# Eight-batch decoder layer on one core: the scan's sums written time-major by transposes, and four additions moved from VectorE to TensorE

## The chip, the cores and the metric

One core of one Trainium2 chip. The time is device microseconds of one execution; a run's state and its granted TensorE clock are given with it. TensorE's clock has two levels, 1.2 and 2.4 GHz; a granted clock of 1.00 is 2.4 GHz throughout.

## What is computed

Input x is 8 batches of 256 tokens with 256 features, and a context of the same shape. Each token goes through a Mamba block, cross-attention with a feed-forward part, and a mixture of 160 experts with 8 chosen per token and one shared expert. A norm without scale follows each of the three.

```python
xz = x @ in_proj_w.T; x_in, z = split(xz)                      # 512 + 512 channels
u = silu(conv4(x_in) + conv_b)
dt, B, C = split(u @ x_proj_w.T); delta = softplus(dt @ dt_proj_w.T + b)
h_t = h_{t-1} * exp(delta_t * A) + (delta_t * u_t) * B_t        # 512 channels x 16 states
y = sum_n h[n] * C[n] + u * D;  y = y * silu(z)
x1 = layernorm(x + y @ out_proj_w.T)
attn = softmax(q k.T / 16) @ (ctx Wv + bv) @ Wo + bo
x2a = layernorm(x1 + 2 ctx + attn) * g1 + b1
x2 = layernorm(x1 + layernorm(x2a + relu(x2a W1 + b1) W2 + b2) * g2 + b)
out = layernorm(x2 + sum of the 8 chosen experts + shared(x2))
```

## The kernel before

Everything is fp32, 128 partitions wide, with the five engines programmed separately and joined by semaphores. The front part is a software pipeline over batches: `turn(s, p)` handles, on every engine, the scan of batch s together with the projections of batch s+1 and s+2, the first norm and the attention of batch s-1, the feed-forward part of s-2, and the router and scatters of s-3 and s-4. Its instruction order is written out by hand in each engine's `turn`, and every engine executes its own list in order. A turn has s from -2 to 7; `tail()` finishes the last batches. Then the experts' stage runs over blocks of 128 rows, and a last stage adds up and writes the output.

The scan of a batch has 16 tiles t, tile t being channel chunk c = t // 4 (128 channels on the partitions) and state group gr = t % 4 (four states by 256 times in the free dimension). For each tile ScalarE writes exp(delta A) into a PSUM tile DA (`decay`, L722 and L725), GpSimd writes delta u B into `inf` (`inflow`, L462), VectorE scans (`scan`, L1668) and multiplies with C into `hb` (`outflow`, L1675), and TensorE adds the four states up in the bank Y by four products with the identity (`sum_`, L1123), 16 products per chunk. The buffers hold two DA tiles, three `inf` and four `hb`, so decay t waits for outflow t-2, inflow t for scan t-2 having started, outflow t for sum t-4.

After each chunk's four sums VectorE runs `y`: Y = u D + Y (L1681), then u = Y silu(z) (L1684), with channels on the partitions; `out_proj` (L1135) uses u as the stationary operand. z comes from `in_proj` (L1087), channels on the partitions, and is copied by ScalarE (`z_in`, L674).

Other additions on VectorE: `v_` adds the values' bias between scan 12 and outflow 12 (L1690), `ln0` adds the residual (L1704), `ln2` adds base2 (L1729), `shared_out` adds x2 to the shared expert's output between scan 0 and outflow 0 (L1753) and the result is stored by the SP queue. Statistics follow with bn_stats (L1694) and bn_aggr (L1698), GpSimd takes the root (`ln_root`, L468 to L473), ScalarE normalises in place (L769). GpSimd's list also has the affine parts and 16 indirect scatters a turn (L515) from turn 4 on; in turn 3 it has the eight of batch 0 alone.

Of the kernel before, what the change touches and what calls it, by code (L numbers as in the profile page):

```python
# [80 lines left out]
def decoder_kernel(nc, a, out):  # L81
    ctx = ExitStack()
    with ctx:
# [24 lines left out]
        b_dt = sb("b_dt", [P, NC])  # L108
        a_neg = sb("a_neg", [P, NC, NS])
# [43 lines left out]
        k_scaled = sig("k_scaled")  # L153
# [21 lines left out]
        y_du = sig("y_du", NC)  # L175
# [4 lines left out]
        out_f, r0_d = sig("out_f"), sig("r0_d")  # L180
# [6 lines left out]
        ff_f, ff_c = sig("ff_f"), sig("ff_c")  # L187
# [52 lines left out]
        acc = sb("acc", [P, QT, D])  # L240
# [35 lines left out]
        full, used = xin[:, 0, 0:NE], xin[:, 1, 0:1]  # L276

# [151 lines left out]
        def front_gpsimd(pool):  # L429
# [65 lines left out]
            def base2_(b):  # L495
                pool.wait_ge(aff1_d.sem, aff1_d.at(b, 2))
                if ff_c.at(b - 1, 1, True):
                    pool.wait_ge(ff_c.sem, ff_c.at(b - 1, 1))
# [151 lines left out]
        def front_scalar(act):  # L650
# [19 lines left out]
            def z_in(b, p, f):  # L670
                if f == 0 and y_d.at(b - 2, NC, True):
                    act.wait_ge(y_d.sem, y_d.at(b - 2, NC))
# [40 lines left out]
            def decay(b, p, t):  # L713
                gr, c = t % NG, t // NG
                if t == 0:
                    act.wait_ge(dl_d.sem, dl_d.at(b, 1))
                    if isinstance(b, int) and b == 0:
                        act.wait_ge(k_scaled.sem, 2)
# [7 lines left out]
                ins.then_inc(decay_d.sem, 1)  # L726

# [38 lines left out]
            def normalise(b, i, src):  # L766
                act.wait_ge(root_d[i].sem, root_d[i].at(b, 4))
                for q in range(QT):
                    ins = s.activation(src[:, q, :], src[:, q, :], ACT.Identity, bias=off[:, i, q:q + 1], scale=rs[:, i, q:q + 1])  # L769
                ins.then_inc(norm_d[i].sem, 1)  # L770
# [8 lines left out]
            def shared(b):  # L779
                act.wait_ge(sh_f.sem, sh_f.at(b, 1))  # L780
                act.wait_ge(ranked.sem, ranked.at(b, 1))
                s.activation(hth, QA[:, 0:T], ACT.Tanh, scale=0.5).then_inc(sh_c.sem, 1)

# [26 lines left out]
            def first_batch():  # L810
# [29 lines left out]
                s.activation(sz[0][:, :, :], sz[0][:, :, :], ACT.Silu).then_inc(gate_d.sem, 1)  # L840

            first_batch()
            def turn(s, p):
                if exists(s) and s > 0:
                    decay(s, p, 1)
                    decay(s, p, 2)
# [33 lines left out]
                if exists(s - 1):  # L880
                    normalise(s - 1, 0, x1[1 - p])
# [31 lines left out]
                if exists(s):  # L913
                    k_(s)
                    decay(s, p, 12)
                    decay(s, p, 13)
                if exists(s - 2):
                    normalise(s - 2, 2, x2[p])
                if exists(s + 2) and s > -2:
                    x_in(s + 2, 0)  # L920
                if s == -1:
# [3 lines left out]
                if exists(s - 2):  # L925
                    normalise(s - 2, 3, x2[p])
# [4 lines left out]
                if exists(s - 1):  # L931
                    normalise(s - 1, 1, x2a)
# [91 lines left out]
            def tail():  # L1024
                chosen_exp(L5)
# [1554 lines left out]
```

## Time and profile before

| | |
|---|---|
| median of 3 runs | 1104.54 us (1101.55 to 1105.68) |
| the profiled execution | 1106.44 us, its span 1104.7 us |
| mean granted clock | 0.951 |
| TensorE busy | 955.0 us (86%), 4878 records |
| VectorE busy | 838.1 us (76%), 1640 |
| ScalarE busy | 631.5 us (57%), 1560 |
| GpSimd busy | 746.9 us (68%), 648 |

The page gives shares over the whole span. The front part runs from 0 to about 753 us, with the first scan at 43 us and the last at 650 us; the experts' stage runs from about 757 us. A turn is told by its scans. Columns of a timeline row are: start, duration of the group, engine, line, operation, output and inputs, count, and in brackets the idle time before it and who ended it.

### The profile page before, as it was taken

The page shows a single profiled execution, that of the slowest core. Times are in us where ns is not written, and L with a number is a line of the kernel's source. Part 1 is how long each engine was busy: PE and PEld are TensorE (multiplying, and loading weights), DVE is VectorE, ACT ScalarE, POOL GpSimd, SP SyncE. Part 2 cuts the span into 40 slices and gives each one's busy share as a digit, 9 for nine tenths or more (in the row PEclk, how much of TensorE's full clock was granted, in tenths as well). Part 3 has the DMA queues.
Part 4 walks back from the last instruction along what each step waited for, and adds up shares of the span by engine and source line. Part 5 has one row for each costly group of instructions (what it writes and reads, how often), then busy time and mean ns, then how long its engine had stood idle before and what let it go on. Part 6 is the DMA issues. An engine that isn't in the chain of part 4 may idle for free. (4 is left out here: it accounts for less than half of the span.)

```text
span 1104.7 us, 17544 instructions
## 1 busy us (share of the span) xinstructions
PE 955.0 (86%) x4878; PEld 799.0 (72%) x4878; DVE 838.1 (76%) x1640; ACT 631.5 (57%) x1560; POOL 746.9 (68%) x648
## 2 busy tenths in 40 slices
PE   6698979999999999999988989705999899999386
PEld 4476758788888888888866877605878787788264
DVE  0669999999999999999999984663655555555277
ACT  4776686785875876866855543403645455555200
POOL 1444585757679889888988886563777777777500
PEclk9698999999999999999989989967999999999799
DMA  7472764835115224224143112438998989988486
GB/s 241 172 244 91 233 197 153 262 106 172 41 35 179 77 64 150 72 96 142 39 142 96 43 61 74 160 111 273 328 305 261 293 287 284 295 277 258 157 341 265
DMA packets 118252, 195.46 MB, mean 177 GB/s; under 512 B 17476, under 2 KB 83170, under 8 KB 115714
## 3 DMA queue, kind: packets, MB, share of 16 engines
q1 hardware_dynamic: 79682, 134.54, 37.8%
q0 software_dynamic: 16512, 35.19, 8.7%
q10 hardware_dynamic: 21952, 24.51, 6.9%
q8 instruction: 42, 0.69, 0.3%
q14 instruction: 64, 0.52, 0.2%
HBM read 155.21 MB, written 75.64 MB: 209 GB/s over the span
## 5 line engine op out<-in xcount | busy, mean ns | idle before, releaser
L462 POOL TENSOR_TENSOR inf_all<-bc_all,du 128x1024 f32<-128x1024 f32 x128 | 300.6, 2367 | 97.0 <-DVEq L1666 48.5
L1668 DVE TENSOR_TENSOR_SCAN DA<-DA,inf_all 128x1024 f32<-128x1024 f32 x128 | 293.1, 2290 | 15.6 <-ACT DA L725 12.7
L2223 POOL DMA_INDIRECT yp_dram<-u,sz x216 | 212.9, 986 | 79.3 <-issue 41.7
L1123 PE MATMUL Y<-hb_all,ident 128*128 128x256 f32 x1024 | 247.3, 389 | 12.5 <-DVE u L1684 12.5
L1123 PEld LDWEIGHTS Y<-hb_all,ident 128*128 128x128 f32 x1024 | 197.2, 195 | 44.8 <-DVE u L1684 16.4
L725 ACT ACTIVATE DA<-dl,a_neg 128x255 f32<-128x255 f32 x512 | 211.9, 461 | 0.2
L2290 ACT ACTIVATE u<-DA,sz 128x256 f32<-128x256 f32 x216 | 102.6, 475 | 112.6 <-DMA yp_dram<-u,sz 79.6
L1675 DVE TENSOR_TENSOR hb_all<-DA,bc_all 128x1024 f32<-128x1024 f32 x128 | 155.8, 1218 | 8.2 <-DVE DA L1668 1.0
L2258 PE MATMUL DA<-hb_all,sz 128*128 128x256 f32 x432 | 136.6, 398 | 18.8 <-ACT sz L2283 17.7
L2251 PE MATMUL DA<-sz,hb_all 128*128 128x128 f32 x864 | 132.9, 277 | 2.9 <-issue 2.9
L2251 PEld LDWEIGHTS DA<-sz,hb_all 128*128 128x128 f32 x864 | 114.3, 193 | 3.7 <-issue 3.3
L2390 DVE COPY sz<-QA 128x256 f32<-128x256 f32 x108 | 45.8, 424 | 89.4 <-PE QA L2242 86.1
L515 POOL DMA_INDIRECT xe_dram<-x2e,ad_i x80 | 86.3, 1078 | 18.3 <-issue 17.1
L2258 PEld LDWEIGHTS DA<-hb_all,sz 128*128 128x128 f32 x432 | 65.5, 191 | 30.0 <-ACT sz L2283 28.4
L722 ACT ACTIVATE DA<-zeros 128x4 f32<-128x4 f32 x128 | 22.4, 175 | 104.3 <-DVE hb_all L1675 101.4
L2283 ACT ACTIVATE sz<-DA 128x128 f32<-128x128 f32 x216 | 59.1, 273 | 36.2 <-PE DA L2251 24.5
L1087 PE MATMUL PB<-xt,w_in 128*128 128x256 f32 x224 | 57.5, 402 | 16.8 <-DMA xt<-in_xT 9.5
L2242 PE MATMUL PB<-ident,inf_all 128*128 128x128 f32 x216 | 41.8, 276 | 34.8 <-DMA inf_all<-xe_dram 34.8
L2390 DVE COPY sz<-PB 128x256 f32<-128x256 f32 x108 | 45.8, 424 | 25.8 <-PE PB L2242 25.3
L2242 PEld LDWEIGHTS PB<-ident,inf_all 128*128 128x128 f32 x216 | 30.7, 143 | 45.8 <-DMA inf_all<-xe_dram 35.2
L1087 PEld LDWEIGHTS PB<-xt,w_in 128*128 128x128 f32 x224 | 43.8, 200 | 27.2 <-DMA xt<-in_xT 9.9
L1096 PE MATMUL PB<-xin,w_tap 128*128 128x256 f32 x224 | 51.1, 380 | 2.7 <-ACT du L667 2.0
(460 smaller groups left out, 1589.3 us busy)
## 6 DMA issues: line engine op xcount, KB each, us to landing
hb_all<-in_w_moe SPq DMA_DIRECT2D x216, 256.0 KB
bc_all<-bc_dram SPq DMA_DIRECT2D x32, 1024.0 KB, 5.9
inf_all<-xe_dram SPq DMA_DIRECT2D x216, 140.0 KB
bc_all<-yp_dram SPq DMA_DIRECT2D x16, 1024.0 KB, 6.9
xe_dram<-zeros ACTq DMA_DIRECT2D x2, 7420.0 KB, 26.0
xe_dram<-zeros ACTq DMA_DIRECT2D x1, 7560.0 KB, 27.1
yp_dram<-u,sz POOLq DMA_INDIRECT x216
xt<-in_xT SPq DMA_DIRECT2D x8, 256.0 KB, 5.8
```

The costliest lines, as they stand in the source:

```text
L462: g.tensor_tensor(inf[(b * NTAU + t) % NI][:, :, :], bc[gr][:, 0, :, :], du[p][:, c, :].unsqueeze(1).to_broadcast([P, SG, T]), ALU.mult).t ...
L515: g.indirect_dma_start(xe_dram, bass.IndirectOffsetOnAxis(ap=ad_i[b % 2][:, q, k:k + 1], axis=0), x2e[p][:, q, :].bitcast(I32), None).then ...
L725: ins = s.activation(da[:, n, 1:T], dl[p][:, c, 1:T], ACT.Exp, scale=a_neg[:, c, st:st + 1])
L1087: ins = mm(pair(PB)[:, i, :], w_in[:, k, c * P:(c + 1) * P], xt[:, k, :], start=k == 0, stop=k == KD - 1)
L1123: ins = mm(Y[:, 0:T], ident[:, :], hb[t % NH][:, n, :], start=gr == 0 and n == 0, stop=gr == NG - 1 and n == SG - 1, skip_group_check=True)
L1668: v.tensor_tensor_scan(da[:, :], da[:, :], inf[(b * NTAU + t) % NI][:, :, :].rearrange("p n t -> p (n t)"), 0.0, ALU.mult, ALU.add).then_i ...
L1675: v.tensor_tensor(hb[t % NH][:, :, :], states(DA[t % NDA]), bc[t % NG][:, 1, :, :], ALU.mult).then_inc(outflow_d.sem, 1)
L2223: g.indirect_dma_start(yp_dram, bass.IndirectOffsetOnAxis(ap=pid[:, half * UNROLL + s_:half * UNROLL + s_ + 1], axis=0), ys[s_][:, :], Non ...
L2251: ins = mm(UP[s_ % 2][:, 0:P], wt[s_][:, k * INTER:(k + 1) * INTER], xgT[s_ % 2][:, k, :], start=k == 0, stop=k == KD - 1)
L2258: mm(DN[s_ % 2][:, 0:D], h1[s_ % 2][:, :], wt[s_][:, KD * INTER:], start=True, stop=True).then_inc(dn_f.sem, 1)
L2290: s.activation(ys[s_][:, :], DN[s_ % 2][:, 0:D], ACT.Identity, scale=both[:, s_, 0:1]).then_inc(dn_c.sem, 1)
L2390: v.tensor_copy(xgT[s_ % 2][:, :, :], XT[s_ % 2][:, 0:KD * P].rearrange("p (k t) -> p k t", k=KD)).then_inc(xgT_c.sem, 1)
```

## The change

The sums of the scan are written time-major. Each 128x128 half of a state is the stationary operand of a transpose that accumulates in `YT`, a view of the bank Y with times on the partitions (two halves of 128 times by 128 channels). u D is added by a product of u with a diagonal matrix `d_tap` that ScalarE makes at the start (`skip_`). z is projected time-major too, with xt as the stationary operand and 512 channels moving, so the gate `gated` (a view of `sz`) is time-major, and `y` is one product by VectorE. The gated rows are turned back by transposes (`gated_turned`, two per batch of four transposes each, into QF and QA; for the last batch the second into DA1[0]) and copied into u by ScalarE (`gated_out`).

The residual, base2 and x2 are added by one 512-column product with the identity at the start of `out_proj`, `ffn2` and `shared_out`; the values' bias by a product with the identity in `v_`. Statistics read the PSUM banks; ScalarE's `normalise` of norms 0 and 2 reads the bank and writes the SBUF tile. ScalarE copies the values and the shared expert's sum out. `acc` becomes the same memory as `base2`, so that `base2_` on GpSimd also waits for the store of the batch before. In TensorE's order the sum of tile 1 and the turned rows of batch s-1 come ahead of `out_proj`.

```diff
             def in_proj(b, f):
+                if f < 2: ...
+                else:
                     for k in range(KD):
+                        ins = mm(PB[:, :], xt[:, k, rows_half(f - 2)], w_in[:, k, DI:], start=k == 0, stop=k == KD - 1)
+            def skip_(b, p, c):
+                if y_d.at(b, c, True):
+                    pe.wait_ge(y_d.sem, y_d.at(b, c))
+                else:
+                    pe.wait_ge(a_exp.sem, 2)
+                for q in range(QT):
+                    mm(YT[:, q, :], u[p][:, c, rows_half(q)], d_tap[:, c, :], start=q == 0, stop=False, skip_group_check=True)
             def sum_(b, t):
                 for n in range(SG):
-                    ins = mm(Y[:, 0:T], ident[:, :], hb[t % NH][:, n, :],
-                             start=gr == 0 and n == 0, stop=gr == NG - 1 and n == SG - 1, skip_group_check=True)
+                    for q in range(QT):
+                        ins = mm(YT[:, q, :], hb[t % NH][:, n, rows_half(q)], ident[:, :], is_transpose=True,
+                                 start=False, stop=gr == NG - 1 and n == SG - 1, skip_group_check=True)
+            def gated_turned(b, p, half, bank):
+                if half == 0:
+                    pe.wait_ge(y_d.sem, y_d.at(b, 2))
+                    if norm_d[2].at(b - 2, 1, True):
+                        pe.wait_ge(norm_d[2].sem, norm_d[2].at(b - 2, 1))
+                elif b == L7: ...
+                else:
+                    pe.wait_ge(y_d.sem, y_d.at(b, NC)) ...
+                for i in range(2):
+                    c = 2 * half + i
+                    for q in range(QT):
+                        ins = tr(pair(bank)[:, i, rows_half(q)], gated[p][:, q, c * P:(c + 1) * P], ident[:, :])
+                ins.then_inc(gT_f.sem, 1)
             def out_proj(b, p):
+                pe.wait_ge(gT_c.sem, gT_c.at(b, 2))
+                pe.wait_ge(res_in.sem, res_in.at(b, 16))
+                mm(QA[:, :], ident[:, :], x1[p][:, :, :].rearrange("p q d -> p (q d)"), start=True, stop=False, skip_group_check=True)
             def v_(b):
                 for q in range(QT):
+                    mm(pair(PB)[:, q, :], ident[:, :], rows[:, BV, :], start=True, stop=False)
             def y(b, p, c):
-                v.scalar_tensor_tensor(Y[:, 0:T], u[p][:, c, :], d_par[:, c:c + 1], Y[:, 0:T],
-                                       ALU.mult, ALU.add).then_inc(y_du.sem, 1)
-                dve.wait_ge(y_du.sem, y_du.at(b, c + 1))
-                v.tensor_tensor(u[p][:, c, :], Y[:, 0:T], sz[p][:, c, :], ALU.mult).then_inc(y_d.sem, 1)
+                at = slice(c * P, (c + 1) * P)
+                v.tensor_tensor(gated[p][:, :, at], YT, gated[p][:, :, at], ALU.mult).then_inc(y_d.sem, 1)
```

ScalarE's new functions and their places in its `turn`:

```diff
+            def gated_out(b, p, half, bank):
+                act.wait_ge(gT_f.sem, gT_f.at(b, half + 1))
+                s.activation(u[p][:, 2 * half:2 * half + 2, :], pair(bank), ACT.Copy).then_inc(gT_c.sem, 1)
+            def shared_out(b):
+                act.wait_ge(so_f.sem, so_f.at(b, 1)) ...
+                s.activation(acc[:, :, :], pair(QA), ACT.Copy).then_inc(acc_d.sem, 1)
                     decay(s, p, 1)
+                if exists(s - 3):
+                    shared_out(s - 3)
                     decay(s, p, 2)
                     ...
                     conv_out(s + 1, 1 - p, 1)
+                if exists(s - 1):
+                    gated_out(s - 1, 1 - p, 1, QA)
                     decay(s, p, 3)
                     ...
                     decay(s, p, 12)
+                    copy_out(s, v_f, PB, vv, v_c)
                     decay(s, p, 13)
                     ...
                     x_in(s + 2, 0)
+                if exists(s):
+                    gated_out(s, p, 0, QF)
                     decay(s, p, 14)
```

TensorE's `turn`: `gated_turned(s-1, .., 1, QA)`, `skip_(s, p, 0)`, `sum_(s, 0)`, `sum_(s, 1)`, then `out_proj(s-1)` and `in_proj(s+1, 3)`; `skip_` before sums 4, 8 and 12; `gated_turned(s, p, 0, QF)` after `in_proj(s+2, 1)` and before `skip_(s, p, 3)`. In the tail `gated_turned(L7, 1, 1, DA1[0])` follows `ffn1_6(0)`, and ScalarE's `gated_out` of it follows `chosen_exp(L5)`.

## Rows read from the trace of the kernel before

**Rows 1.** Windows of three turns: busy PE, PEld, DVE, ACT, POOL; clock; DMA share; GB/s.

```profile
43.00:118.00 75.00, 67.36 (x272) 53.02 (x272) 62.81 (x44) 51.80 (x114) 39.17 (x17) 0.90 0.45 147
343.70:422.30 78.60, 77.74 (x367) 65.47 (x365) 76.56 (x97) 57.28 (x136) 68.92 (x56) 1.00 0.31 103
579.50:653.00 73.50, 64.44 (x286) 54.01 (x285) 70.50 (x91) 38.50 (x104) 66.04 (x57) 0.93 0.20 67
```

**Rows 2.** Waits, 420 to 500 us: who, for whom, us in total, times, longest.

```profile
POOL ve L468 <- DVE mv L1698: 4.8, 3, 3.5
POOL xe_dram L515 <- issue: 3.6, 16, 0.3
```

**Rows 3.** Timeline of VectorE in a full turn: scans, outflows and additions.

```profile
414.50 2.29 DVE L1668 TENSOR_TENSOR_SCAN DA<-DA,inf_all 128x1024 f32<-128x1024 f32 x1
...
422.31 2.29 DVE L1668 TENSOR_TENSOR_SCAN DA<-DA,inf_all 128x1024 f32<-128x1024 f32 x1
424.51 0.67 DVE L1753 TENSOR_TENSOR acc<-QA,x2e 128x512 f32<-128x512 f32 x1
425.10 1.21 DVE L1675 TENSOR_TENSOR hb_all<-DA,bc_all 128x1024 f32<-128x1024 f32 x1
...
429.48 0.47 DVE L1681 SCALAR_TENSOR_TENSOR Y<-u,d_par,Y 128x256 f32<-128x256 f32 x1
429.98 0.42 DVE L1684 TENSOR_TENSOR u<-Y,sz 128x256 f32<-128x256 f32 x1
430.32 1.21 DVE L1675 TENSOR_TENSOR hb_all<-DA,bc_all 128x1024 f32<-128x1024 f32 x1
...
440.90 0.67 DVE L1704 TENSOR_TENSOR x<-QA,x 128x512 f32<-128x512 f32 x1
441.60 0.75 DVE L1694 BATCH_NORM_STATS2 stats<-x 128x6 f32<-128x256 f32 x2
...
458.86 2.29 DVE L1668 TENSOR_TENSOR_SCAN DA<-DA,inf_all 128x1024 f32<-128x1024 f32 x1
461.25 1.23 DVE L1675 TENSOR_TENSOR hb_all<-DA,bc_all 128x1024 f32<-128x1024 f32 x1
...
466.30 2.29 DVE L1668 TENSOR_TENSOR_SCAN DA<-DA,inf_all 128x1024 f32<-128x1024 f32 x1
```

**Rows 4.** Timeline of GpSimd in the same turn.

```profile
401.12 0.23 POOL L468 TENSOR_SCALAR ve<-mv 128x2 f32<-128x2 f32 x1 [3.50 <-DVE mv L1698]
...
411.95 6.99 POOL L462 TENSOR_TENSOR inf_all<-bc_all,du 128x1024 f32<-128x1024 f32 x3
...
442.95 0.23 POOL L468 TENSOR_SCALAR ve<-mv 128x2 f32<-128x2 f32 x1 [1.10 <-DVE mv L1698]
...
463.72 2.37 POOL L462 TENSOR_TENSOR inf_all<-bc_all,du 128x1024 f32<-128x1024 f32 x1
```

**Rows 5.** Timeline of TensorE: two sums and what follows; four transposes and their follower.

```profile
402.06 3.62 PE L1123 MATMUL Y<-hb_all,ident 128*128 128x256 f32 x16
405.51 1.89 PE L1087 MATMUL PB<-xt,w_in 128*128 128x256 f32 x8
...
412.93 0.60 PE L1141 MATMUL QF<-ident,x2e 128*128 128x128 f32 x4
413.37 3.62 PE L1096 MATMUL PB<-xin,w_tap 128*128 128x256 f32 x16
```

**Rows 6.** A sum after a wait in the last turn: timeline of TensorE, window of clock.

```profile
642.68 3.78 PE L1123 MATMUL Y<-hb_all,ident 128*128 128x256 f32 x8 [3.78 <-DVE u L1684]
...
640.00:652.00 12.00, 9.32 (x34) 7.92 (x35) 11.25 (x13) 4.46 (x10) 11.08 (x14) 0.72 0.21 73
```

**Rows 7.** Diagonal copies by ScalarE (groups by shape), VectorE's timeline in the first turn.

```profile
L807 ACT ACTIVATE w_tap<-ident,w_conv 128x128 f32<-128x128 f32 x16 | 4.8, 386 | 0.0
...
65.27 2.30 DVE L1668 TENSOR_TENSOR_SCAN DA<-DA,inf_all 128x1024 f32<-128x1024 f32 x1 [8.05 <-ACT DA L725]
```

**Rows 8.** VectorE's timeline in the tail, the first norm of the last batch.

```profile
659.88 0.78 DVE L1935 TENSOR_TENSOR x<-DA,x 128x256 f32<-128x256 f32 x2 [0.81 <-PE DA L1453]
```

More of the change, by code:

```diff
@@ L239, in decoder_kernel @@
         hs = sb("hs", [P, T])
-        acc = sb("acc", [P, QT, D])
+        acc = base2
         stats = sb("stats", [P, 4, QT, 6])
@@ L276, in decoder_kernel @@
         full, used = xin[:, 0, 0:NE], xin[:, 1, 0:1]
+        YT = Y[:, 0:T].rearrange("p (q d) -> p q d", q=QT)
+        gated = [t[:, :, :].rearrange("p c t -> p (c t)").rearrange("p (q d) -> p q d", q=QT) for t in sz]
         def pair(bank):
@@ L840, in first_batch @@
                 s.activation(sz[0][:, :, :], sz[0][:, :, :], ACT.Silu).then_inc(gate_d.sem, 1)
+                for c in range(NC):
+                    ins = s.activation(d_tap[:, c, :], ident[:, :], ACT.Copy, scale=d_par[:, c:c + 1])
+                ins.then_inc(a_exp.sem, 1)
             first_batch()
@@ L1083, in in_proj @@
                     pe.wait_ge(proj_c.sem, proj_c.at(b, f if f < 2 else f + 2))
-                for i in range(2):
-                    c = 2 * f + i
+                if f < 2:
+                    for i in range(2):
+                        c = 2 * f + i
+                        for k in range(KD):
+                            ins = mm(pair(PB)[:, i, :], w_in[:, k, c * P:(c + 1) * P], xt[:, k, :],
+                                     start=k == 0, stop=k == KD - 1)
+                else:
                     for k in range(KD):
-                        ins = mm(pair(PB)[:, i, :], w_in[:, k, c * P:(c + 1) * P], xt[:, k, :],
-                                 start=k == 0, stop=k == KD - 1)
+                        ins = mm(PB[:, :], xt[:, k, rows_half(f - 2)], w_in[:, k, DI:], start=k == 0, stop=k == KD - 1)
                 ins.then_inc(proj_f.sem, 1)
@@ L1235, in ffn2 @@
                     q, k = n // KF, n % KF
-                    ins = mm(pair(QF)[:, q, :], hT[:, k, q * P:(q + 1) * P], w_2[:, k, :], start=k == 0, stop=k == KF - 1)
+                    if n == 0:
+                        pe.wait_ge(aff1_d.sem, aff1_d.at(b, 3))
+                        mm(QF[:, :], ident[:, :], base2[:, :, :].rearrange("p q d -> p (q d)"), start=True, stop=False, skip_group_check=True)
+                    ins = mm(pair(QF)[:, q, :], hT[:, k, q * P:(q + 1) * P], w_2[:, k, :], start=False, stop=k == KF - 1, skip_group_check=True)
                 if q == QT - 1 and k == KF - 1:
@@ L1347, in first_batch @@
                     pe.wait_ge(proj_c.sem, f + 5)
-                    projected(FB[1 - f], f + 2)
+                    for k in range(KD):
+                        ins = mm(FB[1 - f][:, :], xt[:, k, rows_half(f)], w_in[:, k, DI:], start=k == 0, stop=k == KD - 1)
+                    ins.then_inc(proj_f.sem, 1)
             first_batch()
@@ L1384, in turn @@
                 if exists(s):
+                    skip_(s, p, 1)
                     sum_(s, 4)
```

111 lines of the change are left out of this document (54 added, 57 removed).

## Prediction

> **What bounds the kernel now.** I read the busy time by turn first. In a full turn (343.7 to 422.3 us) TensorE is busy 77.7 of 78.6 us and VectorE 76.6, GpSimd 68.9, ScalarE 57.3 [rows 1]. Two engines look full, so the waits decide. VectorE has no wait in the answer for 344 to 500 us. GpSimd has two kinds: 4.8 us in 80 us for VectorE's statistics, and 3.6 us before its scatters that nothing else can use [rows 2]. The timeline of VectorE shows its instructions end to end, and the timeline of TensorE too. TensorE however works on things that were ready long ago: the pair of sums that it starts at 402.06 [rows 5] is that of tiles 9 and 10, and its like one turn of 78.6 us on would start at 480.7, while scan 10 there starts at 466.30 [rows 3] and its outflow is done some 4 us later: 10 us old. So TensorE follows with a lag that VectorE never has to wait for, and **VectorE sets the turn**, TensorE being about 1 us from doing so and GpSimd 4.8 us. Four turns are of this length; the first (43 to 118 us) and the last (579.5 to 653 us) have more slack on all engines [rows 1]. After 653 us a chain through the last batch's norms, router and scatters leads into the experts' stage, which the change does not touch and which only moves with its start.
>
> **VectorE, removed.** Prices are start to start, since neighbours overlap. A y step is now 429.48 to 430.32, 0.84 us for two instructions; the product alone takes 0.42 and its follower starts some 0.08 before its end, so 0.34 stays and 0.50 goes, four times a turn [rows 3]: 2.0 us. The time-major product has as many elements and again one operand in PSUM, so I keep its price. The first norm's addition is 440.90 to 441.60, 0.70 us; the third norm's has the same shape and is taken alike: 1.4 us. The shared expert's sum lies between scan 0 and its outflow: scan start to outflow start is 2.79 us with it (422.31 to 425.10) and 2.39 without anything between (458.86 to 461.25), so only 0.40 goes; the values' bias lies alike after scan 12: 0.8 us for both. Sum **4.2 us a turn**: 74.4 in place of 78.6. The statistics read PSUM in place of SBUF, which I cost at nothing: at 0.05 us an instruction it would be 0.2 us a turn.
>
> **TensorE.** Two sums take 402.06 to 405.51, 3.45 us for 16 records, 1.73 each (every fp32 product leaves two records). Four transposes of 128x128 fp32 take 412.93 to 413.37, 0.11 us each and one record each [rows 5]. A sum becomes eight of them, 0.88 us; 16 sums give back 16 x 0.85 = 13.6 us. No row shows a transpose that accumulates. The bounds are 0.11 us (the plain one) and 0.22 (a 256-column record, the price of now for the same elements); I take 0.11, since the operands and the mode are those of the plain one. Added: u times diag(D), 16 records of 128 columns at 0.11, 1.8 us; the residual, base2 and x2 through the identity, three products of 512 columns, each twice two records of 256, 0.86 us, so 2.6; the values' bias, four records, 0.86; eight transposes of the gated rows, 0.9. Together 6.1. TensorE's need falls by **7.5 us to about 71 us** a turn and it stops being close to the bound.
>
> **ScalarE** gets four copies of 128x512 from PSUM a turn (two gated, the values, the shared sum) at about 0.6 us, 2.4 us on top of 57.3 of 78.6: there is room, but its order matters. The values' copy stands before decay 13, which scan 13 needs 8 us later; the shared sum's stands before decay 2 and ends before the outflow that decay 2 awaits; those are free. The second gated copy stands before decay 3 behind product, transposes and in_proj: my walk through the rows' distances gives 0 to 0.4 us of late decay 3. The first stands before decay 14 and must await in_proj 1 and the transposes; in a full turn it ends where ScalarE now still waits for in_proj 0, so nothing; in the first turn, where VectorE waits more, about 0.8 us. Queued behind each such copy are the decays and the x_in, z_in and conv copies on which TensorE's projections hang. Four more diagonal copies (diag(D)) stand ahead of the first turn's work on ScalarE, at 4.8/16 = 0.3 us each [rows 7], 1.2 us; the chain from there to decay 4 is what VectorE waits 8.05 us for at 65.27 [rows 7], so it is paid in full. What the DMA queues gain in waits is a store of the shared sum that must be out before GpSimd writes base2 again: it can start at about 425 us, GpSimd writes at 438, so it is covered.
>
> **What is late next: GpSimd.** From its wait for the third norm's statistics (ended 401.12) it runs a fixed list until inflow 10 (starts 463.72, 2.37 us) with two short waits in it, 0.22 and the 1.10 ending at 442.95 [rows 4]. With VectorE earlier both vanish, and that is all that GpSimd gains: inflow 10 ends 1.3 us earlier, at 464.8. VectorE reaches scan 10 (now 466.30 [rows 3]) with v 0.4, y 4 x 0.5 less one, shared 0.4, norm 0.7, 3.0 us saved, at 463.3. Likewise inflow 14 (first of three from 411.95, 2.33 each) ends at 414.1, while scan 14 (now 414.50) would start at 413.6. So VectorE waits about 0.5 and 1.0 us a turn, and the turn is 64 us of GpSimd plus 12 of VectorE: **75.9 us, 2.7 saved in place of 4.2**. This holds where GpSimd issues all 16 scatters in a turn, from the norm of turn 3 to that of turn 6, three intervals. Before, it has eight or more scatters fewer to issue and VectorE's saving counts.
>
> **Sum.** First turn: two y to scan 10, bias and third y (which now waits for the slower sums), less 0.8 and the 1.2 of diag(D): 0.4. Second: three y more, norm, bias: 3.1. Third: 3.8. To the norm in turn 3: 3.3. Three full intervals: 8.1. To the norm in turn 7: that interval lacks the next batch's softplus, GpSimd's own 74.0 us is the longest, 1.4. From there GpSimd's list to inflow 14 carries the end: 0. After it, the last y's result goes through four transposes and a ScalarE copy before the two last output products, while VectorE waits 0.81 us for them even now [rows 8]: 0.8 us lost. Sum: 0.4 + 3.1 + 3.8 + 3.3 + 8.1 + 1.4 - 0.8 = **19.3 us**. The profiled execution took 1106.44 with a span of 1104.7; span after 1085.4, execution 1087.1. It lies 1.9 above the median of the three runs shown, 1104.54, and I predict against that median: **1085**.
>
> **Rivals.** (a) *GpSimd does not hold it back*: its instructions could shrink a little, or the order be met. Then VectorE's whole saving counts: 0.4 + 3.1 + 3.8 + 3.3 + 4 x 4.2, then 0.9 for the last bias and third y, less 0.8, is 27.5, time 1077. Against it stands the fixed list of [rows 4]. (b) *ScalarE's order takes more*: with 1 to 2 us a turn of late decay 3 or 14 in eight turns, 8 to 14 us less, time 1092 to 1099. For it: both new copies await TensorE, which awaits VectorE. Against it: ScalarE still waits for outflows before most decays. (c) *Slower: the accumulating transpose costs 0.22 us.* Then the 13.6 us do not come back and TensorE needs 77.7 + 6.1 = 84 us in a full turn: it becomes the bound, 6 us over in three turns, some 5 in the turns beside, little elsewhere, about 20 us in all, time 1125. It decides from 0.11 + 7.5/128 = 0.17 us per transpose on. (d) *The clock.* At 642.68 TensorE had waited 3.78 us, and its next eight records took 3.78 us where eight take 1.9; the stretch 640 to 652 shows a granted clock of 0.72, while full turns show 1.00 [rows 1, 6]: 1.2 GHz for a while after a wait. TensorE will now have such waits, before the sum after the third y above all. One such fall a turn costs some 2.5 us of its work, which it has. If transposes ran at 1.2 GHz throughout, they would need 13.6 us more, as in (c): 1125 again; from 15 us at half clock a turn on the change is a loss. Transposes among matmuls stand in turns with a clock of 1.00, which speaks against it, but there they are 16 in 367 records. The Trainium skill, TensorE: Matmul & The Clock Gate, Part 4 (PE-mode transpose), says that transposes do not count as work for the clock in the way matmuls do; by that rule (d) is the outcome, and no run here has a stretch that is mostly transposes. (e) *Nothing*: the saving is swallowed by a wait I have not seen, 1099 to 1110.
>
> **How the numbers follow.** Forecast (1079 to 1092) 0.56, (a) 0.13, (b) 0.13, (c) 0.04, (d) 0.06, (e) 0.08. What a measurement of this kernel can tell from no change is about 0.5%, 5.5 us. Faster by more (below 1099) is the first three less the edge of (b), 0.81; within is most of (e) and that edge, 0.08; slower is (c), (d) and the end of (e), 0.11. The range for 8 in 10 takes in (a) and (b): 1075 to 1100. The unknown costs lie inside: PSUM statistics 0.2 x 6, late decays 0 to 0.4 x 7.
>
> **What would show it.** Scan 0 to scan 0 in full turns near 76 us (74.4: rival a; over 78: c or d). VectorE waiting before scans 10 and 14 for GpSimd's inflow, about 1.5 us a turn; if ScalarE's decay is named, b. GpSimd's wait for statistics falling from 4.8 to about 2 us. Transposes of the sum starting 0.11 us apart. TensorE busy near 71 us a turn with idle stretches, and a clock a little under 1.00. The y step being one instruction of 0.42 us, scan to outflow 2.39 us. The prediction is wrong if the transposes start over 0.17 us apart, if the clock stays low over most of a turn, or if VectorE's waits in a turn are over 4 us.

## The result and the profile after

The changed kernel takes 1099.97 us (median, 1097.44 to 1102.97), the kernel before 1105.49 on the same chip (1101.55 to 1112.46). The ratio is 0.9953, with a 95% interval of 0.994 to 0.9965: 5.5 us, or 0.5%, where 19.3 us were forecast. The profiled execution took 1102.97 us, with a span of 1101.2. The page's first part:

```profile
span 1101.2 us, 17894 instructions
## 1 busy us (share of the span) xinstructions
PE 907.7 (82%) x5074; PEld 751.9 (68%) x5074; DVE 811.8 (74%) x1582; ACT 644.1 (58%) x1593; POOL 746.8 (68%) x648
```

TensorE lost 47 us of busy time and VectorE 26, and hardly any of it arrived. From scan 0 of one turn to scan 0 of the next (the last turn: scan 0 to scan 15), in us; turns 3 to 6 are the full ones:

| kernel | first scan | turn 0 | 1 | 2 | 3 | 4 | 5 | 6 | last | scan 15 |
|---|---|---|---|---|---|---|---|---|---|---|
| before | 43.1 | 74.8 | 70.3 | 77.1 | 78.5 | 78.5 | 78.6 | 78.6 | 70.5 | 650.0 |
| after | 42.1 | 76.2 | 70.0 | 75.7 | 78.5 | 78.9 | 79.0 | 79.6 | 69.7 | 649.6 |
| after, second profile | 42.3 | 72.6 | 69.9 | 75.6 | 78.6 | 78.9 | 78.9 | 79.4 | 69.7 | 646.0 |
| v_later | 42.4 | 73.4 | 69.9 | 74.3 | 75.7 | 76.8 | 76.8 | 77.6 | 68.2 | 635.1 |

The full turns, where most of the gain was due, are as long as before or longer. The window of one, and VectorE's waits in it (who, for whom, us in total, times, longest), answer to [rows 1, 2]:

```profile
342.40:421.34 78.94, 72.33 (x391) 59.45 (x391) 73.25 (x89) 58.78 (x139) 68.98 (x56) 0.98 0.30 101
```

```profile
DVE sz L1755 <- PE Y L1163: 1.4, 1, 1.4
DVE x2e L1792 <- POOL x2e L509: 1.2, 1, 1.2
DVE DA L1741 <- POOL inf_all L465: 0.8, 1, 0.8
DVE hb_all L1748 <- PE Y L1163: 0.2, 1, 0.2
```

VectorE, 3.3 us less busy than before, now waits 3.6 us where it had no wait at all. Two of the waits are in no sentence of the forecast: 1.2 us before the third norm's addition (`ln3`), for GpSimd, and 1.4 us before the last `y` of a batch, for the sum of tile 15.

**The wait before the third norm's addition.** ScalarE, GpSimd and VectorE after the second norm's statistics (start, duration, engine, line, operation, count, idle time before and who ended it):

```profile
399.84 0.60 ACT L740 ACTIVATE vv<-PB 128x512 f32<-128x512 f32 x1 [2.35 <-PE PB L1271]
...
400.43 1.66 ACT L731 ACTIVATE DA<-dl,a_neg 128x255 f32<-128x255 f32 x4
402.03 1.00 ACT L781 ACTIVATE x2e<-QF,off,rs 128x256 f32<-128x256 f32 x2
...
403.11 1.69 POOL L509 TENSOR_TENSOR x2e<-x2e,rows 128x512 f32<-128x512 f32 x1 [1.12 <-ACT x2e L781]
...
404.83 0.69 DVE L1792 TENSOR_TENSOR x2e<-x2e,x 128x512 f32<-128x512 f32 x1 [1.16 <-POOL x2e L509]
```

ScalarE idles 2.35 us for TensorE's values, copies them, and only then computes decay 13 and the normalisation. GpSimd had the root ready at 400.76 and waits 1.12 us for ScalarE, VectorE 1.16 us for GpSimd. GpSimd's product also takes longer than before, 1.69 us where it was 1.28: it starts beside VectorE's `du`, which ends at 403.67. So some 0.4 us of the 1.16 are GpSimd's own.

**The wait before the last y.** TensorE from the third gate to the sum of tile 15, and then windows of TensorE (length, its busy time and records, granted clock, DMA share, GB/s), the last one from v_later (below) with the same 30 records:

```profile
409.20 0.71 PE L1156 MATMUL Y<-d_tap,u 128*128 128x128 f32 x4 [2.80 <-DVE sz L1755]
409.75 1.04 PE L1163 MATMUL Y<-ident,hb_all 128*128 128x128 f32 x8
410.63 0.62 PE L1200 MATMUL QF<-ident,x2e 128*128 128x128 f32 x4
...
421.48 1.75 PE L1326 MATMUL QA<-x2e,ident 128*128 128x512 f32 x2 [2.46 <-DVE hs L1803]
423.02 1.91 PE L1328 MATMUL QA<-ws_d,hs 128*128 128x256 f32 x4
424.73 3.89 PE L1130 MATMUL PB<-xin,w_tap 128*128 128x256 f32 x16
428.45 1.04 PE L1163 MATMUL Y<-ident,hb_all 128*128 128x128 f32 x8
```

```profile
406.40:409.20 2.80, 0.00 (x1) 1.00 0.86 297
409.20:415.00 5.80, 5.59 (x32) 1.00 0.59 192
415.00:418.97 3.97, 3.91 (x28) 1.00 0.65 230
418.97:421.48 2.51, 0.06 (x2) 1.00 1.02 304
421.48:425.00 3.52, 3.52 (x7) 0.55 0.97 299
421.48:429.40 7.92, 7.92 (x30) 0.78 0.70 230
...
412.66:418.80 6.14, 6.14 (x30) 1.00 0.79 292
```

TensorE, no longer 10 us behind, waits 2.46 us for VectorE's `hs`, its clock falls to 0.55, and the shared expert's output, the convolution and the sum then take 7.9 us, where the same records at full clock take 6.1. The longer idle stretch before it, 2.80 us ahead of the sum after the third y, left the clock at 1.00. The rows of TensorE also show what held: a sum of eight transposes takes 409.75 to 410.63, 0.88 us, against 1.73 [rows 5].

### The profile page after: what moved, and what is told of

Read it like the earlier page. It is cut to its first block and busy times, and to the rows that moved or that the text cites. A ratio compares the mean times of both kernels' runs of the same rounds, so it can differ in the third digit from the quotient of the medians.

```text
span 1101.2 us, 17894 instructions
## 1 busy us (share of the span) xinstructions
PE 907.7 (82%) x5074; PEld 751.9 (68%) x5074; DVE 811.8 (74%) x1582; ACT 644.1 (58%) x1593; POOL 746.8 (68%) x648
## 5 line engine op out<-in xcount | busy, mean ns | idle before, releaser
L2270 POOL DMA_INDIRECT yp_dram<-u,sz x216 | 212.8, 985 | 79.6 <-issue 44.2
L2337 ACT ACTIVATE u<-DA,sz 128x256 f32<-128x256 f32 x216 | 102.4, 474 | 111.5 <-DMA yp_dram<-u,sz 82.1
L1163 PE MATMUL Y<-ident,hb_all 128*128 128x128 f32 x1024 | 134.8, 282 | 0.8 <-DVE hb_all L1748 0.8
L1163 PEld LDWEIGHTS Y<-ident,hb_all 128*128 128x128 f32 x1024 | 122.8, 147 | 8.4 <-issue 1.9
L1130 PE MATMUL PB<-xin,w_tap 128*128 128x256 f32 x224 | 55.7, 405 | 5.5 <-ACT xin L665 3.8
L1130 PEld LDWEIGHTS PB<-xin,w_tap 128*128 128x128 f32 x224 | 45.1, 205 | 14.8 <-ACT xin L665 5.0
L1288 PE MATMUL QF<-fT,w 128*128 128x256 f32 x192 | 46.6, 386 | 0.1
```

The costliest lines, as they stand in the source:

```text
L1130: ins = mm(pair(PB)[:, i, :], w_tap[:, c * TAPS + k, :], xin[:, c, k:k + T], start=k == 0, stop=k == TAPS - 1)
L1163: ins = mm(YT[:, q, :], hb[t % NH][:, n, rows_half(q)], ident[:, :], is_transpose=True, start=False, stop=gr == NG - 1 and n == SG - 1, sk ...
L2270: g.indirect_dma_start(yp_dram, bass.IndirectOffsetOnAxis(ap=pid[:, half * UNROLL + s_:half * UNROLL + s_ + 1], axis=0), ys[s_][:, :], Non ...
L2337: s.activation(ys[s_][:, :], DN[s_ % 2][:, 0:D], ACT.Identity, scale=both[:, s_, 0:1]).then_inc(dn_c.sem, 1)
```

## The experiments

Each kernel is the kernel after the change with the edit shown, unless it says otherwise.

**v_later**: ScalarE copies the values behind the normalisation.

```diff
                     decay(s, p, 12)
-                    copy_out(s, v_f, PB, vv, v_c)
                     decay(s, p, 13)
                 if exists(s - 2):
                     normalise(s - 2, 2, x2[p], pair(QF))
+                if exists(s):
+                    copy_out(s, v_f, PB, vv, v_c)
```

> ScalarE copies the values out behind the third norm's normalising, not ahead of it and decay 13. Theory A (a copy that waits for TensorE stands ahead of work that VectorE needs): in the changed kernel GpSimd waits 1.1 us for the normalised rows and VectorE 1.2 us for GpSimd's product before the next norm's residual; both waits go, inflow 14 comes 1.1 us earlier too, and each of six turns is 1.1 to 1.5 us shorter: 7 to 9 us less than the changed kernel, about 1092 us. Theory B (GpSimd's fixed list of scatters, inflows and products holds the turn, as forecast): what is saved here comes back as a wait before scans 10 and 14, the time stays within 2 us of the changed kernel's 1100.

Measured: 1089.77 us, ratio 0.9837 (0.9807 to 0.9866). Full turns of 75.7, 76.8, 76.8 and 77.6 us. In the second of them VectorE waits 0.4 us for inflow 14 and 0.2 for a sum; the wait before the last y is gone too, which this edit does not touch. TensorE's idle time before the shared expert's output is 1.62 us there in place of 2.46, and its clock 1.00.

**conv_first** (TensorE's part of the edit shown): TensorE computes the convolution and the sum of tile 15 ahead of the shared expert's output, and ScalarE's copies follow that order.

```diff
                     sum_(s - 1, 14)
-                    shared_out(s - 3, 1 - p)
                     conv_(s + 1, 1)
                     sum_(s - 1, 15)
+                    shared_out(s - 3, 1 - p)
                     in_proj(s + 1, 2)
```

> On TensorE the convolution of the next batch and sum 15 stand ahead of the shared expert's output, which waits for VectorE; on ScalarE the copy of its result stands behind the convolution's copy. Theory A: the 1.4 us that VectorE waits before the last product of a batch goes in turns 3 to 6 (and 0.2 to 0.5 us of late decay 3 with it): 5 to 7 us less than the changed kernel, about 1094 us. Theory B: returned before scan 10, within 2 us. Theory C (TensorE is short of throughput, not badly ordered): it only moves, VectorE waits for another sum by as much, within 1 us.

Measured: 1094.02 us, ratio 0.988 (0.9855 to 0.9905), full turns of 76.6, 77.2, 77.1 and 77.9. In turn 3 the wait before the last y is gone and the 1.2 us for the third norm are not. From turn 4 on TensorE reaches the values earlier against VectorE, ScalarE's copy starts 0.07 us after scan 12 (0.94 in the kernel after), and the named wait for the third norm is gone too. Part of it only changed its form: the product delta times u, which stands before the norm on VectorE, takes 2.07 to 2.28 us there and 1.84 in v_later, where it took 1.22 in the kernel after. Either move alone removed both named waits in turns 4 to 6, and together they bring no more, as the next kernel shows. So the two are linked.

**diag_early** (the four diagonal copies of D ahead of decay 0 of the first turn) and **all_three** (the three edits together).

> The four diagonal copies stand ahead of the first decay, where ScalarE is idle for 2.7 us. Theory A: the first turn's chain to decay 4 gets back their 1.26 us, and the convolution there runs at the full clock again (6.2 us back to 3.7), since the idle time of TensorE before it is 0.7 in place of 1.8 us: VectorE's wait before scan 4 falls from 10.5 to about 8 us, 2.5 to 3.5 us in all, about 1097 us. If the clock there does not depend on that idle time: 1.3 us.

> The three moves together. Theory A: they add up, as they act on three different waits: full turns of 76.0 to 76.6 us in place of 78.9, about 15 us less than the changed kernel, 1085 us. Theory B: full turns stay over 78 us with VectorE waiting for GpSimd's inflows. The forecast's bound by GpSimd's list, 75.9 us a turn, would only show here: as a wait before scan 10.

Measured: diag_early 1100.01 us, ratio 0.9925 (0.9901 to 0.9949); its interval overlaps that of the unaltered kernel. TensorE's idle time before its second projection is 0.69 us, as before the change, where the kernel after has 1.77 and in its second profile 1.52: the copies do delay that chain, by 0.8 to 1.1 us. The convolution, expected back at 3.7 us, took 5.53. all_three 1090.79 us, 0.9849 (0.9824 to 0.9874), full turns of 75.6 to 76.9, no different from v_later and short of the 1085 expected.

**v_vector**: the values' bias back on VectorE, without TensorE's product with the identity and ScalarE's copy.

```diff
             def v_(b):
                 for q in range(QT):
-                    mm(pair(PB)[:, q, :], ident[:, :], rows[:, BV, :], start=True, stop=False)
                     scan(s, 12)
+                    v_(s)
                     outflow(s, 12)
```

> The values' bias is taken back: VectorE adds it between scan 12 and outflow 12, TensorE's product with the identity and ScalarE's copy of the values are gone. My theory: the two waits of VectorE in a full turn of the kernel after the change (1.2 us for the third norm's rows, 1.4 us for the sum before the last y) are links of one loop. A late copy of the values makes the third norm late, VectorE waits, TensorE then idles 2.8 and 2.5 us, its clock falls (0.68 from 420 to 425 us), the shared expert's products, the convolution and the last sum take 7.9 us in place of 6.2, y waits, and TensorE is behind when it reaches the values again. Then this edit removes both waits and costs VectorE 0.4 us: full turns of 77.2 us (76.8 with the copy moved, plus 0.4), about 1093 where the kernel before takes 1108. Rival, each wait has its own cause in the order of the queues: the wait before the last y stays at 1.4 us, full turns of 78.6, about 1101.

Measured: 1091.12 us, ratio 0.9851 (0.9801 to 0.9902). No wait for the third norm. The wait before the last y stood in two of four turns, and this tells its cause. TensorE and the last y of two turns:

```profile
337.58 1.13 PE L1324 MATMUL QA<-x2e,ident 128*128 128x512 f32 x2 [2.00 <-DVE hs L1807]
338.54 1.88 PE L1326 MATMUL QA<-ws_d,hs 128*128 128x256 f32 x4
340.21 4.50 PE L1129 MATMUL PB<-xin,w_tap 128*128 128x256 f32 x16
...
345.70 0.42 DVE L1753 TENSOR_TENSOR sz<-Y,sz 128x256 f32<-128x256 f32 x1 [1.36 <-PE Y L1162]
...
415.35 1.13 PE L1324 MATMUL QA<-x2e,ident 128*128 128x512 f32 x2 [2.01 <-DVE hs L1807]
416.32 1.03 PE L1326 MATMUL QA<-ws_d,hs 128*128 128x256 f32 x4
417.18 3.62 PE L1129 MATMUL PB<-xin,w_tap 128*128 128x256 f32 x16
...
422.02 0.41 DVE L1753 TENSOR_TENSOR sz<-Y,sz 128x256 f32<-128x256 f32 x1
```

The same order, the same idle time of 2.00 us. Where the clock fell (0.69 over 337.44 to 340.44) y waited 1.36 us; where it stayed at 1.00 it did not wait. The two turns with the wait took 77.8 us each, the two without 75.7 and 76.8. My theory that the late third norm alone brings the other wait fell with this: the clock brings it, and the late norm only makes the idle time longer (2.46 us in turns 4 to 6 of the kernel after, where the clock fell each time, in both of its profiles; in turn 3 it fell behind 1.99). What decides between a fall and none at the same 2.00 us is not shown.

**keep_busy**: seven products of 256 columns a turn that nobody reads fill TensorE's two idle stretches.

```diff
                     gated_turned(s, p, 0, QF)
+                    pe.wait_ge(gT_c.sem, gT_c.at(s, 1))
+                    for i in range(4):
+                        mm(pair(QF)[:, i % 2, :], ident[:, :], w_in[:, 0, 0:T], start=True, stop=True)
                     skip_(s, p, 3)
...
                     sum_(s - 1, 14)
+                if exists(s + 1) and s >= 0 and exists(s - 3):
+                    pe.wait_ge(proj_c.sem, proj_c.at(s + 1, 3))
+                    for i in range(3):
+                        mm(pair(PB)[:, i % 2, :], ident[:, :], w_in[:, 0, 0:T], start=True, stop=True)
                     shared_out(s - 3, 1 - p)
```

> The kernel after the change with 7 products of 256 columns more a turn on TensorE, whose results nobody reads: four after ScalarE's copy of the first gated half (ahead of the diagonal product of chunk 3), three ahead of the shared expert's output. They fill the time in which TensorE waited 2.8 and 2.5 us, and no order and no wait of the others changes. Loop theory: the clock stays at 1.00 there, the shared expert's output, the convolution and the last sum take 6.2 us in place of 7.9, the wait before the last y falls from 1.4 to 0.2 us or less, and with TensorE earlier the wait for the third norm's rows falls too, to 0.6 or less: full turns of 77 to 77.5 us, 1092 to 1096 where the kernel before takes 1108. Rival, the orders of the queues alone: added work can't help; full turns of 78.9 or more, 1103 or more.

Measured: 1099.01 us, ratio 0.9929 (0.9904 to 0.9953). VectorE's waits in the full turn:

```profile
DVE x2e L1799 <- POOL x2e L509: 1.2, 1, 1.2
DVE DA L1748 <- POOL inf_all L465: 0.8, 1, 0.8
DVE hb_all L1755 <- PE Y L1163: 0.2, 1, 0.2
```

With useless work added turn 4 fell from 78.9 to 77.8 us: the clock is 1.00 there and the wait before the last y is gone. The wait for the third norm stayed at 1.2, against my expectation. So each of the two has a cause of its own: ScalarE's order for the norm, the clock after an idle stretch for y. The last turn became 2.0 us longer (71.7 against 69.7; its wait for the third norm is 4.5 us where it was 2.8), which takes over a third of the 5.3 us that the four full turns gained. The interval of the ratio overlaps that of the kernel after, so the turns show the gain and the whole time hardly does; 1092 to 1096 us were expected.

**port_1, port_2, port_3.** With both waits gone, v_later's turn 4 is 76.8 us, of which 0.6 are waits: 76.2, not the 74.4 of my sum. The missing 1.8 us are inside instructions. In all_three, VectorE and GpSimd:

```profile
433.74 4.67 POOL L465 TENSOR_TENSOR inf_all<-bc_all,du 128x1024 f32<-128x1024 f32 x2
...
436.72 1.72 DVE L1824 CAST x2e<-ti 128x16 f32<-128x16 uint32 x1
438.36 0.16 DVE L1826 TENSOR_SCALAR pr<-pr 128x16 f32<-128x16 f32 x1
```

The conversion of 128x16 numbers takes 0.17 us in the tail. Here it takes 1.72 and ends at 438.44; the pair of inflows beside it ends at 438.41. Two more instructions do the same (us, turns 4 to 6):

| instruction of VectorE | alone | before | after | v_later |
|---|---|---|---|---|
| conversion of the indices | 0.17 | 0.40 to 0.41 | 0.71 to 1.07 | 1.20 to 1.59 |
| softplus subtraction | 1.22 | 1.27 to 1.37 | 1.86 to 1.88 | 1.81 to 1.82 |
| delta times u | 1.22 | 1.49 to 1.50 | 1.22 | 1.84 to 1.86 |

port_1 is all_three with the conversion at the end of its group, scatter 2 behind inflow 13, and inflow 14 ahead of two roots. port_2 also moves delta times u behind the second norm's statistics. port_3 is port_1 with inflow 7 behind three scatters:

```diff
                     inflow(s, p, 6)
-                    inflow(s, p, 7)
                     scatter(s - 4, p, 12)
                     scatter(s - 4, p, 13)
                     scatter(s - 4, p, 14)
+                    inflow(s, p, 7)
                     scatter(s - 4, p, 15)
```

> The variant with all three moves, and the work of GpSimd and VectorE set so that three VectorE instructions with both inputs in SBUF or a small conversion no longer start beside a tensor instruction of GpSimd: the conversion of the experts' indices goes to the end of its group, scatter 2 goes behind inflow 13 (which then ends before the softplus subtraction), inflow 14 goes ahead of two norm roots with scatter 5 behind them. Theory: VectorE loses time since it now reaches these three instructions while GpSimd holds what both need; each then waits for the end of GpSimd's instruction (conversion 1.36 to 1.72 us against 0.17 in the tail, subtraction 1.82 to 1.91 and product 1.84 against 1.22 in early turns). Expected: conversion 0.2 to 0.6, subtraction 1.22 to 1.3, product unchanged 1.84, wait before scan 14 gone (0.4): full turns of 74.9 to 75.3 us in place of 76.8, about 1084 where all three moves gave 1091. Rival, GpSimd's list sets the turn or the loss only moves to other instructions: full turns of 76.5 or more, 1090.

> As the one before it (port_1), and VectorE computes delta times u after the second norm's statistics instead of ahead of the third norm's addition, where GpSimd has only short instructions. Same theory: the product falls from 1.84 to 1.22 to 1.4 us, full turns of 74.3 to 74.7 us, about 1082. Rival: the third norm's addition, now earlier, waits for GpSimd's row product instead (0.5 us or more named as a wait), full turns as in port_1.

> port_1 with one thing more: GpSimd issues three scatters between inflow 6 and inflow 7 and the fourth behind it, so that the weights and addresses of the router on VectorE run beside scatters and not beside an inflow. In port_1 the conversion fell to 0.17 us but the next instruction from SBUF to SBUF (the addition of 1 to the probabilities, 0.16 alone) took 2.15 and ended with inflow 7. Theory: it is a lock that any such instruction meets, so moving the inflow and not the instruction gives the time back: that addition 0.2 to 0.5 us, full turns of 74.4 to 74.9 us in place of 76.2, about 1082 where port_1 gave 1087 and the kernel before takes 1105. Rival: the scatters hold it as long (0.96 us each), or inflow 7 comes too late for scan 7 and VectorE waits as much: full turns of 76 or more.

Measured: port_1 1087.75 us, ratio 0.9826 (0.9761 to 0.989), port_2 1087.85, 0.9831 (0.9783 to 0.988), port_3 1088.82, 0.9841 (0.9825 to 0.9858): no different from v_later or from each other, and my expectations of 1082 to 1084 missed. The turns 4 to 6 of port_1 take 76.1 to 76.3 us, 0.5 to 1.3 less than in v_later, and 74.9 to 75.3 were expected. Each instruction that I moved away came down to its time alone (conversion 0.17, subtraction 1.22, product 1.22 in port_2), and another took the wait over. In port_1 it is the addition of 1 to the probabilities, which takes the conversion's place:

```profile
436.93 2.15 DVE L1825 TENSOR_SCALAR pr<-pr 128x16 f32<-128x16 f32 x1
```

In port_2 VectorE waits 0.7 us for GpSimd's third norm row instead. In port_3 the turn in which none of the router's instructions is lengthened took 75.5 us (the subtraction and the product are, 1.94 and 1.84), and the next took 77.9. In that one the conversion of the addresses starts beside a scatter, 0.57 us ahead of inflow 7, and lasts as long as the inflow:

```profile
516.22 2.97 DVE L1862 CAST ad_i<-ad_f 128x16 int32<-128x16 f32 x1
...
516.79 2.35 POOL L465 TENSOR_TENSOR inf_all<-bc_all,du 128x1024 f32<-128x1024 f32 x1
```

The conversion ends at 519.19 and the inflow at 519.14. So it is not one instruction that is tied to GpSimd's: a conversion, an addition of a constant and a product of two SBUF operands each were. GpSimd is busy for 69 of 76.5 us, so a faster VectorE is likely to meet it somewhere.

**gate_only** and **adds_only**: the two halves of the change. gate_only has the time-major gate, with all four additions on VectorE as before. adds_only is the kernel before with the four additions on TensorE and ScalarE's two copies, and the sums as before.

> The time-major gate alone: all four additions are back on VectorE (first norm's residual, third norm's base2, values' bias, shared expert's sum) and the products with the identity and ScalarE's two copies for them are gone. By my prediction's prices VectorE pays 2.2 us a turn for that. Theory: what the additions gave, their places in the orders of ScalarE and TensorE took back. So no wait for the third norm's rows; VectorE 76.6 us of its own plus about 1 us of waits inside instructions for GpSimd: full turns of 77.2 to 78.0 us, 1094 to 1098 where the kernel before takes 1105, that is a little faster than the whole change. Rival: the additions are worth their 2 us a turn, and the waits come from the gate: full turns of 80 or more, 1105 or more.

> The kernel before the change with the four additions alone on TensorE, ScalarE's two copies at the places that the change gives them; gate and sums as before, channels on the partitions. The prediction said that TensorE was 1 us from setting the turn: 77.7 us of its own and 3.5 us for the added products make 81.2, more than the 78.6 of before. Theory: TensorE becomes the bound, full turns of 81 to 82 us, 1115 to 1120 where the kernel before takes 1105, VectorE waiting before y for sums, clock 1.00. Rival: TensorE's busy time is no bound, VectorE's 2.2 us count: full turns of 76.5 to 77.5, 1094 to 1098.

Measured: gate_only 1098.54 us, ratio 0.992 (0.9903 to 0.9937), full turns of 77.5 to 79.2 (1094 to 1098 us and turns of 77.2 to 78.0 were expected). adds_only 1126.05 us, ratio 1.0174 (1.0147 to 1.0201), 6 us beyond the expected 1115 to 1120, with full turns of 82.1. A full turn of adds_only, and VectorE's waits in it:

```profile
340.00:422.10 82.10, 81.01 (x377) 67.60 (x376) 74.04 (x93) 58.23 (x136) 67.58 (x56) 1.00 0.30 97
```

```profile
DVE x2e L1745 <- POOL x2e L503: 3.4, 1, 3.4
DVE Y L1699 <- PE Y L1135: 2.2, 3, 1.3
```

TensorE is busy 81.0 us, as the prediction's terms give, 77.7 + 3.5 = 81.2, at a clock of 1.00 in a turn of 82.1: it is the bound. VectorE's longest wait is again the one for the third norm, behind ScalarE's copy of the values, for which ScalarE idles 4.27 us; how much of the loss is that copy's place was not separated. In these orders the additions are affordable only with the transposed sums. The gate alone is no worse than the whole change, so the additions' 2.2 us of VectorE a turn brought nothing as they were placed; with the values' copy moved (v_later, 0.9837) they do.

**after_again**: the kernel after the change, unaltered, for a second profile.

> The kernel after the change once more, unaltered, for a second profile. In its first profile the convolution at 51.65 us ran at half clock (6.16 us for 16 records against 3.72 before), which cost the first turn 2.4 us, and the execution lay 3.0 us above the kernel's own median. Kernels with the same code up to that point had the clock up by then. Theory: when the clock rises there is chance of the single execution, while the full turns are not: expected first turn 73 to 75 us in place of 76.2 if the clock comes early, full turns 78.5 to 79.6 us again with VectorE waiting 1.2 and 1.4 us in each, time 0.995 of the kernel before. Rival: the four diagonal copies ahead of the first turn delay the rise by themselves: 76 us again, and 6.16 us for that convolution.

Measured: 1101.13 us, ratio 0.9955 (0.9942 to 0.9969). The full turns are the same to 0.2 us. The first turn is 72.6 us in place of 76.2, since the clock rose earlier. The convolution in the first profile, then in the second:

```profile
51.65 6.16 PE L1130 MATMUL PB<-xin,w_tap 128*128 128x256 f32 x16 [0.69 <-ACT xin L665]
```

```profile
51.01 3.73 PE L1130 MATMUL PB<-xin,w_tap 128*128 128x256 f32 x16 [1.55 <-ACT xin L665]
```

So 2.4 us of the first profile's first turn belong to that execution and not to the kernel.

## Why the prediction was wrong

**What held.** The transposes of the sum start 0.11 us apart, accumulating or not, so rival (c) is out. TensorE is busy 72.3 us of a full turn, and 70.8 in v_later, where the clock stays up; the forecast says about 71, its own terms give 77.7 - 7.5 = 70.2. VectorE's saving of 4.2 us is there but for some 0.2: in the turn from 421.34, of 79.0 us, 3.4 are waits and 0.9 more than before are spent inside the three instructions of the table (0.67 for the conversion and 0.55 for the subtraction, less 0.28), which leaves 74.7 against the forecast's 74.4. y is one instruction of 0.42 us. What failed is what stands against it.

**The values' copy costed at nothing.** This is the step that failed first: the copy "stands before decay 13, which scan 13 needs 8 us later; … those are free". I looked at the decay and not at what is queued behind it, the third norm's normalisation, for which GpSimd waits at once and VectorE some 4 us later (`du` ends at 403.67). The wait is 1.2 to 1.4 us in a full turn, 1.9 in turn 2 and 2.8 in the last. Moving the copy by two places makes the kernel 1.2% faster (0.9837 against 0.9953), the full turns by 1.9 to 2.8 us, since the idle stretch behind which the clock falls shrinks with it. That v_later lies near the forecast of 1085 us is in part luck: its full turns lose to GpSimd what the forecast gave it, but inside instructions and not before scans 10 and 14.

**The clock.** Rival (d) had the mechanism, a fall behind a wait, and put it "before the sum after the third y above all". TensorE does wait there, 2.80 us at 409.20, and the clock stays at 1.00; it fell 12 us later, behind the 2.46 us for `hs`. The rival priced one fall at 2.5 us of TensorE's work, "which it has". The fall cost 1.8 (7.9 against 6.1), and TensorE does not have them there: between the end of `hs` (421.42) and the end of scan 1 (about 428.2) VectorE leaves 6.8 us. The cover was read as an amount a turn and not at its place. Cost: 1.4 us a full turn. In a full turn the clock is 0.98 all the same, with some 150 transposes among 391 records (128 of the sums, 8 of the gate, 16 as before), and it fell only behind idle stretches. The Trainium skill, TensorE: Matmul & The Clock Gate, Part 4 (PE-mode transpose), says that the full clock does not engage for transposes, which do not count as work in the same way. The prediction took from this that the turns might stand at half clock; at this mix they do not.

**GpSimd.** I expected it between instructions: 1.0 us before scan 10 and 0.5 before scan 14. Before scan 10 no wait for an inflow was found; before scan 14 it was 0.8 (0.4 in v_later). The rest came inside instructions, 0.6 to 0.9 us a turn more than before, and 1.6 to 2.0 once the other waits are gone. The rows for it were in the trace of before: a conversion of 128x16 that took 0.40 us in the turns and 0.17 in the tail. I took every duration of VectorE as fixed. The Trainium skill, SBUF — State Buffer, Who interferes with whom, says that a VectorE instruction with two SBUF inputs contends with a GpSimd instruction that reads SBUF, and that copies, casts and `tensor_scalar` can take the pair of ports that the two share, an exclusive lock that goes to whoever issues first. The ends 438.44 and 438.41, 519.19 and 519.14 agree with a lock; the order does not show in port_3, where the conversion started 0.57 us ahead of the inflow and still lasted to its end.

**ScalarE's order in the early turns.** In turn 1, where 3.1 us of saving were to count in full, the length went from 70.3 to 70.0. The second gated copy stands before decay 3, and I gave it 0 to 0.4 us:

```profile
128.63 0.60 ACT L736 ACTIVATE u<-QA 128x512 f32<-128x512 f32 x1 [4.20 <-PE QA L1184]
...
131.05 2.30 DVE L1741 TENSOR_TENSOR_SCAN DA<-DA,inf_all 128x1024 f32<-128x1024 f32 x1 [1.99 <-ACT DA L731]
```

It cost 2.0 us there. The same wait is 1.8 us in gate_only, which has the copy, and none in adds_only, which has not. VectorE's waits for decays rose from 1.3 to 4.4 us in that turn, which takes the 3.1 back; the rest is 1.3 us before scan 6, absent in gate_only and not traced further, and 0.6 before scan 14. That is rival (b), with a chance of 0.13, but in one turn and not in eight. Turn 2 brought 1.5 us for 3.8: the 1.9 us of wait for the third norm are the larger part of the difference, and v_later gets 1.3 of it back.

**First turn and tail.** The first turn is 2.2 us shorter in the second profile, against 0.4; I did not separate its parts. In the tail the wait for the last batch's output product is 1.86 us where it was 0.81 [rows 8]; from scan 15 to the addition behind it 10.4 us pass in place of 9.9, so 0.5 of the 0.8 us forecast were lost.

```profile
659.91 0.78 DVE L1982 TENSOR_TENSOR x<-DA,x 128x256 f32<-128x256 f32 x2 [1.86 <-PE DA L1525]
```

**The sum in its place.** By the second profile against before: start 0.7, first turn 2.2, second 0.4, third 1.5, the four full turns -0.1, -0.4, -0.3 and -0.8, last turn 0.8: 4.0 us at scan 15 (650.03 to 646.02), against 20.1 forecast before the tail's loss. What follows scan 15 takes 454.7 us before and 451.7 and 454.0 in the two profiles after, so a single execution's whole time says little at this size. The full turns make up most of the gap: a forecast of 2.7 us each for three, 3.3 and 1.4 beside them, and none came. The range ended at 1100 and took in the median, 1099.97, by a hair, and only because rival (b) was in it: that is luck. What happened is both a queue order and a clock fall, which I had as separate rivals with 0.13 and 0.06, the first at another instruction and the second at another place.

## What to carry to other kernels

When an instruction that waits for another engine is put into an in-order queue, price it for every instruction behind it until the next one that has slack, not for the first. Room on an engine counts at the place where it is needed: TensorE had over 6 us a turn to spare and only 0.7 between `hs` and the sum, where the slower clock took 1.8. Before a faster VectorE is counted, compare the durations of its SBUF instructions beside GpSimd's with those alone; where they differ, an earlier start may only lengthen them.

## What the runs showed of the hardware

A transpose of 128x128 fp32 in an accumulating group keeps the pace of a plain one, 0.11 us, where a 128x256 product leaves two records of 0.22. In the kernel after, TensorE's clock fell behind the idle stretch of 2.5 us before the shared expert's output in turns 4 to 6 of both profiles, and stayed at 1.00 behind one of 2.8 us in turns 4 and 5, so the length of the stretch alone does not decide. In v_vector it fell behind 2.0 us in two turns and not in the other two of the same execution; in v_later it stayed up behind 1.6. Seven products without a use kept it up and shortened turn 4 by 1.1 us. In the first turn the clock was low until 46.3 us in one execution and until 56.6 in another, at the same code. VectorE's conversions of 128x16 numbers took from 0.17 to 2.97 us, the long ones to the end of GpSimd's instruction. It goes the other way too: a scatter of GpSimd that starts beside VectorE's softplus subtraction or delta times u takes 1.8 to 1.9 us in place of 0.96 (394.56 in the kernel after, 405.37 before).
